# Another merge of the step lists of two elements in a four-layer attention and expert kernel

**Profile.** One profiled execution on the slowest core, in us unless ns is written; L12 is line 12 of the kernel. 1 busy time (PEld: TensorE's weight loads), 2 busy tenths in 40 slices (PEclk: granted clock), 3 DMA queues, 4 the chain that ended last, 5 costly groups with the idle time before them and its releaser, 6 DMA issues.

```text
span 4831.1 us, 74385 instructions
## 1 busy us (share of the span) xinstructions
PE 4419.8 (91%) x29184; PEld 3356.5 (69%) x29184; DVE 2963.1 (61%) x7749; ACT 1931.5 (40%) x3134; POOL 111.7 (2%) x196
## 2 busy tenths in 40 slices
PE   7898998989989899898999989898998989999889
PEld 4675866758667596675966759667685666856768
DVE  6556676566665666656665566655676556655655
ACT  3424544243442435424354243542525425253242
POOL 0000000000000000000000000000000000000000
PEclk8998999989999899998999989999999999999999
DMA  2010510103101030010300103001030010200012
GB/s 92 1 42 5 205 36 8 35 22 119 36 14 38 18 123 27 14 38 27 114 27 14 38 27 114 27 14 38 27 114 27 14 38 27 114 27 14 29 44 101
DMA packets 51767, 228.09 MB, mean 47 GB/s; under 512 B 4832, under 2 KB 21216, under 8 KB 31584
## 3 DMA queue, kind: packets, MB, share of 16 engines
q1 hardware_dynamic: 51424, 223.33, 12.9%
HBM read 202.34 MB, written 20.97 MB: 46 GB/s over the span
## 4 chain that ended last, share of the span: by engine, by line
PE 78%; DVE 15%; ACT 5%; issue 2%; POOL 0%; DMA 0%; DVEq 0%; SPq 0%; ACTq 0%
PE w L518 17%; PE w L528 10%; PE o L664 10%; PE w L775 8%; PE w L785 7%; PE o L657 4%; PE w L508 4%; PE w L585 4%; DVE mx L1163 4%; PE w L635 2%; PE w L620 2%; PE w L568 2%; PE w L676 1%; PE w L638 1%; ACT pt_spread L934 1%
## 5 line engine op out<-in xcount | busy, mean ns | idle before, releaser
L1163 DVE TENSOR_REDUCE mx<-w 128x4 f32<-128x1024 f32 x512 | 607.9, 1221 | 123.7 <-PE w L568 100.8
L934 ACT ACTIVATE pt_spread<-w 128x1024 f32<-128x1024 f32 x512 | 519.9, 1024 | 290.7 <-PE w L585 256.3
L664 PE MATMUL o<-pt_spread,va 128*32 128x256 f32 x4096 | 530.8, 397 | 14.4 <-ACT pt_spread L934 13.1
L883 ACT ACTIVATE oth<-w,res 128x256 f32<-128x256 f32 x656 | 277.7, 472 | 623.4 <-PE w L775 447.3
L518 PE MATMUL w<-xnT,stream 128*128 128x256 f32 x1792 | 420.8, 382 | 7.3 <-DVE tmp L1127 3.5
L518 PEld LDWEIGHTS w<-xnT,stream 128*128 128x128 f32 x1792 | 336.5, 190 | 56.8 <-DVE tmp L1127 4.3
L775 PE MATMUL w<-qodd,va_hi 128*128 128x256 f32 x2048 | 349.1, 285 | 2.5 <-ACT oth L883 1.5
L664 PEld LDWEIGHTS o<-pt_spread,va 128*32 128x32 f32 x4096 | 202.2, 111 | 185.3 <-issue 48.3
L1133 DVE SCALAR_TENSOR_TENSOR x<-w,gate,x 128x256 f32<-128x256 f32 x512 | 224.1, 479 | 146.6 <-PE w L785 127.8
L568 PE MATMUL w<-ksp,qsp 32*128 32x256 f32 (+1 forms) x2048 | 266.0, 371 | 49.3 <-DVE mx L1163 23.0
L775 PEld LDWEIGHTS w<-qodd,va_hi 128*128 128x128 f32 x2048 | 285.2, 188 | 12.9 <-ACT oth L883 2.7
(11 more groups left out here) (269 smaller groups left out, 8304.9 us busy)
## 6 DMA issues: line engine op xcount, KB each, us to landing
stream_lo<-split SPq DMA_DIRECT2D x56, 1024.0 KB, 4.8
va_hi<-split SPq DMA_DIRECT2D x56, 1024.0 KB, 6.9
stream<-in_moe_dram SPq DMA_DIRECT2D x80, 384.0 KB, 3.1
stream<-in_resident_dram SPq DMA_DIRECT2D x8, 2048.0 KB, 7.6
raw<-in_moe_dram SPq DMA_DIRECT2D x8, 1024.0 KB, 6.4
split<-va_hi SPq DMA_DIRECT2D x8, 1024.0 KB, 8.6
split<-stream_lo SPq DMA_DIRECT2D x8, 1024.0 KB, 10.5
stream<-in_resident_dram SPq DMA_DIRECT2D x8, 1024.0 KB, 4.7
```

Of the source, the lines that this page charges most:

```text
L664: mm = pe.matmul(o[g:g + 32, 0:T], by_heads(plan, s)[:, kt, plan.v_of(h), :], p[:, a * 512 + kt * T:a * 512 + (kt + 1) * T], start=(kt == ...
L883: h = act.activation(dst[:, c, :], w[:, c * T:(c + 1) * T], func, bias=bias[:, c:c + 1], **more)
L934: act.activation(exp_buffer(plan.name + ".exp", s, u), w[:, :], ACT.Exp, scale=scale).then_inc(S["s_P"], 1)
L1163: dve.tensor_reduce(mx[s][:, :, 2 * u:2 * u + 2].rearrange("p t a -> p a t"), w[:, :].rearrange("p (a t k) -> p a t k", a=2, t=TT), AX_X, ...
```

**Old kernel.**

- time, median of 3 runs: 4833.92 us (4832.86 to 4836.56)
- the profiled execution: its time, its span: 4832.86 us, 4831.1 us
- mean granted TensorE clock: 0.954
- TensorE busy: 4419.8 us, 91%
- VectorE busy: 2963.1 us, 61%
- ScalarE busy: 1931.5 us, 40%
- GpSimd busy: 111.7 us, 2%
- instructions: 74385

**Task.**

```python
x = x + tanh(g_xattn[0]) * L0_xattn(layernorm(x), ctx, ...)   # 32 score maps of head size 8, differential
x = x + tanh(g_ffn[0])   * L0_ffn(layernorm(x), ...)          # small nets in three dependent cycles, a global gate
x = x + tanh(g_xattn[1]) * L1_xattn(ctx, layernorm(x), mask)  # 8 heads of 64, keys from context and x
x = x + tanh(g_ffn[1])   * L1_ffn(layernorm(x), ...)          # 8 routed + 2 shared experts
x = x + tanh(g_xattn[2]) * L2_xattn(layernorm(x), ctx, ctx)   # 16 heads of 16
x = x + tanh(g_ffn[2])   * L2_ffn(layernorm(x), ...)          # 16 heads of 8, then 8 experts
x = x + tanh(g_xattn[3]) * L3_xattn(layernorm(x), ctx, ctx)   # one head of 256
x = x + tanh(g_ffn[3])   * L3_ffn(layernorm(x), ...)          # fp8-quantized hidden layer
```

**Patch.** Only the string `ORDER` is another one. It holds the same steps of the same lists, each list in its own order; how they are merged differs. The first 44 characters are the same, and so is a stretch of two lines in the middle (from the attention of the third layer's second part in the fourth pass to the start of the fifth pass); the lines behind that stretch differ in few characters, and all the others are merged anew. Since buffers and semaphore values are derived from the merged list, they follow it. The diff, three lines from each end of the string:

```diff
@@ -212,42 +212,42 @@
 ORDER = (
-    "B718B18IHB11B8II88I8I88888I8888888I88I8II1B8I8I0I0II55I0I0I50II50I50505I0I50A5A50FA5F050505050A52F5AF50AFAFAFAFAFFAF0FAA"
-    "0FAFAFAF0F06F6066A00200AA00A0A70G00200AG0A0GAC0A0G2CAA0AHA0A0AA00C00A00000A00AA0AA00C5A500AA5A5AA0AA0AA5A50AAA50A5A5FA5A"
-    "FAF0FAAF030FFAAFF0F0A00AD00A00A00AAA0H0AA0AA0AA00AA730A0A00AA00AA0A303DA8D0A0A0AAD0000A0A000A00AA00AA00A505A0A50A50A5A05"
...
-    "C00A05AA055A0A5AA0505AA0AAA5AAA05A5AA5FFAAFF0FA00AFFAAFF0F0A00A300A7003A0AA0ADAA00AA00AA00AA00AA00AA00AHA0A033AD00AA0ADD"
-    "00A00A0A000A00AA00AA0A05A05A5A0A0A5500AA505AA5FAF5AFA0FF0AAFAF07F00F00A00A00H0A0AA00AAA0A000A0AA0A00AA550AA05A0A50A5050A"
-    "55AA5FA0FAF0AF0A0FA0FA4FF0F0AHAAEAA0AAA0A7A0A00A0AA0A00A0A0A0AA0A00A00EAA0040A0A0AA00AA00AA0AA0A"
+    "B718B18IHB11B8II88I8I88888I8888888I88I8II188I0IBI0I5I50I050I5I0II5I05050I5I0A550A50FFAAFA50F5AF05AFA50FF0AFAFFA52A5FAF5A"
+    "FAF0AFFFA007A0A026606A0A060GAG0AG0CA0AGH0C00A020C00A00C0A2A0A00AA000A0A000A0A0000AA00505AA0A50AAA505A5A50AA0AAA5A5A5A70A"
+    "0FFAAF0AF0F0AFFAA00FF0F0HA0A03A0DAAA0A3AA0A0A00AA03A0A0A0A00A0A0A0AD03DAAD008AA0AA000A0A00A00A00A008AA0AA050A5A0A5A05050"
...
+    "0A005A0A50AA5A5AA5AA0A5AA0A050AA55A5AAFFAAF0AF0AF7FFAA0FF0F0A00A300A00DA0A0AA0H0AA3A0A0AA00AA0AA0A00A00AA0303AA0A00ADA0A"
+    "D0D000A0A000A0AA00AA00A50A5A05A0A5A05050AA55A75AFA0FA0F0AFAFAFA0F0F0F0A00H0AA00000A00000AAAAA0A0AA05A0A5A0A50A5A05AA0505"
+    "A57AA5FAF0AFA0F0AF0AF0AFFF0A0AAAA0AHAA0AA0A04A0A0A0A0EA0A00A0A4A0A00A00EA0A00A0A0AA0A0A0A0A0AA0A"
 )
```

More of the change, by code:

```diff
@@ L214 @@
 ORDER = (
-    "B718B18IHB11B8II88I8I88888I8888888I88I8II1B8I8I0I0II55I0I0I50II50I50505I0I50A5A50FA5F050505050A52F5AF50AFAFAFAFAFFAF0FAA"
-    "0FAFAFAF0F06F6066A00200AA00A0A70G00200AG0A0GAC0A0G2CAA0AHA0A0AA00C00A00000A00AA0AA00C5A500AA5A5AA0AA0AA5A50AAA50A5A5FA5A"
-    "FAF0FAAF030FFAAFF0F0A00AD00A00A00AAA0H0AA0AA0AA00AA730A0A00AA00AA0A303DA8D0A0A0AAD0000A0A000A00AA00AA00A505A0A50A50A5A05"
-    "05A55A0A0AFA0FAFAF0F70A0AF0A00FF0F00HA000AA00A00A0AA8AA0A0A05A05AA0A5A05A50AA05A05A5A5AF7AFAFI0AFA0FAFA0004FFF49A0AAEAA0"
@@ L219 @@
[L219 to L230, removed]
@@ L231 @@
-    "0AAD03A3A80AA00AA0D0800A000A0A00AA00AA0A0505A0A50A50A5A0505A5A5AA0FAF70A0FAFAFAFAF0F0F00A00H0A0A000A000000AAAAA0A0AI05A0"
+    "B718B18IHB11B8II88I8I88888I8888888I88I8II188I0IBI0I5I50I050I5I0II5I05050I5I0A550A50FFAAFA50F5AF05AFA50FF0AFAFFA52A5FAF5A"
+    "FAF0AFFFA007A0A026606A0A060GAG0AG0CA0AGH0C00A020C00A00C0A2A0A00AA000A0A000A0A0000AA00505AA0A50AAA505A5A50AA0AAA5A5A5A70A"
+    "0FFAAF0AF0F0AFFAA00FF0F0HA0A03A0DAAA0A3AA0A0A00AA03A0A0A0A00A0A0A0AD03DAAD008AA0AA000A0A00A00A00A008AA0AA050A5A0A5A05050"
@@ new lines @@
+    "5A0A55AA5FAF0AFA0FAFAFA70FF00F00HA00A0A0000A00000A0AAAA0A0AA500AA50AA50A50A50A5A055A5A0AFAFAFA0FA0FA0F70AFFHF9AEEAB0AAA0"
+    "4491A0AAI0A901BA0AA90AA009A0A09A00IA091A0A180988A88A880BB88780108IAA000I08808A880HIB08AAI0880A08II08AI0A05050505AI05I0I5"
+    "I0I55I0505050I5I0IAI5IIAI050A5I0AAA5F5AF5AFAF0AFAFAFAF20FAFAFA0F0AFAFAFAF06F6F607A6000AH02AA000AG00AGAG0C0AGA0A00A0AC00A"
+    "AA0C0A2000CA00A0A0A0A00020A0A055A00A50A5AA0A5A5A0A5AA0AA5A5A5A0F0AFAF7F0AA0FFF0A0A0FF0F0A0AD03A003AAAA00AA0AA0AAH0A0A0AA"
@@ new lines @@
+    "0AA00AA00A3030AD0A00A0AAD00DA00A00A00A0A00A0A05A50A05AA0A550A050A5A5AA5F0F8A0AFAFA0FAFA070FF0F0A00A00A00AA0H000AAA00AA0A"
+    "A08A0A0A50A50A5A05A0A5050A55A5AFA0FAF0IAF7A400F0FAA4IF0F1F0AA1AA0AEH1E0A0AAB0A18BAB88A80A808A8A8B0I8A808A808IA0808A8I0IA"
+    "A0A80I870IA001IA0A00AH080880A0BA0II0A0AII00AI50A05050505A050IA5I50I50505I0505I0I505I50AI5IAA5AFAFAF0AFAFAFAF0AF0AF0FAFAF"
+    "AFAF2A0FAF6FF06060A60A0AH00A0A0G0A0GAG0AG07AC00A02AA0C00AA20CA00A0200A0A00A000CA00A05A5A0050A5A055A05AA0A5AAAAAAA5A5AA0F"
@@ new lines @@
+    "0F0AAFFAAFFA0FAFF0F073A0A0D0A00AAAA00AA00AA00AA00A00A00AA0AHA0A0303A3D0A0A0AA0A0ADD00A0A0000A0AA00AA0A05AA0A5A050A5050AA"
+    "505A5AFA5FIAFA0FA0FFA7AF0FF000AH0000A0A00A0A0A0A0A000A0A0A05A05A05A05AA0A5AA0A550IA558AAF0AF07FA0A0FA40FA8FA4F0F10HF1AEA"
+    "1A1AA0A8EBAA088A8B80B8ABIAI80808A0AI8A0A80IA880AI0I0A0IA8A880A8008A00A8A0700A0I0880A01A0II00A0AI0I0I50I505H0IA55I00505AB"
+    "5I05A5005IIA0A55I0I05AA50A0FFA55AF25AFAFAFAF0AFAFFA0FFA00AFAFAFAF06FF670A660200A0A00A00AG0AA0CG0AG0GAC0A0A0A0AAA002A0C00"
@@ L232 @@
+    "0200A00A00A0H0A0A00CAA5A05A0AA55005A50A5AA50AAAAA5A5A0AF00AFAFFAFAFFAAFF0F00A0A3A0D073A00A3AA00HAA0AA000A00A0DA0A00ADA30"
+    "A0A0AA0AA0A00AA0A000000000ADA00A0AA8500AA50A5A05AA05AA5005A5A5AAFA0FA80FA07FAFAFAF0F0F00A00H0A0A000A000000AAAAA0A0AI05A0"
     "5AA05A0A5AA05AA5I00A55A57AFA0FAFA00F40A0FAFA41FF0F0A1AAEA1AH01A8EBABA880A8A0B8A80808BA808IA8I08IA80IAIA08AI0IAI08A0808A0"
     "A80A00A7HAB0800A0I08I00A1A08I0A0IA000I5I05I0505IA05050A50I5055050IA50I505A0AI5I0A55AA5FAFAFA0FAFA2FAF0AF0AFFAFAFAF0A7FA0"
-    "6FA0F6F06F06000200AA0C00A00CA00AG000AGA0GACHCAG0A2A000A0A0A0AA2A000A00AA0A0AA0505A05A0AA5A5050A5AAAA0AAA55A5AA0FFAA0FFAF"
@@ L235 @@
[L235 to L246, removed]
@@ L247 @@
-    "A0AI5I0A0A55AFA5FAFAFAFA0FAFAF0AFF0A0FAF2AFAF06AFA0FF20F6A060602AAH0A007A0G00AGA0GA0CG0A0A0A0CA2A0A0A0ACA000A0000A0A0A00"
-    "C00A05AA055A0A5AA0505AA0AAA5AAA05A5AA5FFAAFF0FA00AFFAAFF0F0A00A300A7003A0AA0ADAA00AA00AA00AA00AA00AA00AHA0A033AD00AA0ADD"
-    "00A00A0A000A00AA00AA0A05A05A5A0A0A5500AA505AA5FAF5AFA0FF0AAFAF07F00F00A00A00H0A0AA00AAA0A000A0AA0A00AA550AA05A0A50A5050A"
-    "55AA5FA0FAF0AF0A0FA0FA4FF0F0AHAAEAA0AAA0A7A0A00A0AA0A00A0A0A0AA0A00A00EAA0040A0A0AA00AA00AA0AA0A"
+    "6FA06FF06F06000020AA00C0A00CA00AG000AGA0AGCHCAG0A2A000A0A0A0AA2A000A00AA0A0AA0505A05A0AA5A5050A5AAAA0AAA5A5A5A7F0F0A0AFF"
@@ new lines @@
+    "AFAFAF0AFF0F00AH30A0A30DA0AAA00AA00A00A00AA0AA0AA00AA00A0A30DAA300AA0DAA0000D00A0A00000A80AA50A0A50A5A05A0A5A50A05A5A5IA"
+    "A0FA80FFA0AF7IAFA0FA000FF000F00A0H0A0A00A0A00AAA0AA00A5A05A0A5A05A0A50A50AA5547A5A0AF0AF00AFA40FAFAFAF01F0F1AEA1A1AA8H0A"
+    "8EA8A0AB0A808AA08A808A80A80A0A808BA0A08A08A8070A00BBIA0AI108IAII0HA08A0AI0A0B88A00AI08800I050AI5II50050I5I0I5I50I5005A5I"
+    "05I05I0AI5500I50A55A50AF2AFAFAFAF7AFA0FAF0AFFA2FAFAFA0F06FAAC6FF06F006A002AA0A00A0AG0GAG0GA0CA0A00A0A0A0A0AA20CA000A0H00"
@@ new lines @@
+    "0A000A0CA0005A5A0A0A5A05A0AAA5A5A0A5AAA05A5A5AFAF0FA0FA0AFFAFA0F000FF0A0A003A7003A0HAA3A0AA0AA0A3A0A0DA00A0A0AA0AA0A0A0A"
+    "ADA0DAD00A0IA0AI00A000000A00AA0A0A5500A5A0A5A500A50A55A5AFA0FAF80A0FAFAFAF0F007F0A00A00A00000A008A0H0AAAA0A00AA505A0A5A0"
+    "5A0A50A50AA554A75A0AFA0FA0FA0F0AF4AFAF10FEHFEABAA0A1A0118A0A88A8BAB80A808A8BIA80A0A808IA8I08A08A0I0IA0IA0IAI0A880A00A08A"
+    "00HB0880A870A10A0II00A8IIA0I0A50A05050I5A050I5I05I050I55I0505A0A55I0I050AA55AF5AFAF0AFAFAFAFAFAF0FA0FA0FAF2AFAFA06FFF60A"
@@ new lines @@
+    "6760020A0A000AAG000AGA0GAGACA000A0AA0AC0A020AC002000A0AH000A00A0A0C0A50A5A5A0A5AA0A5A5AA0AA0A5A0A55A5AF0A0FAF07FAFAFFAAF"
+    "0F0F30A0A0D0A003A003AAA00AA0AA0AA00AA00AA00AA00HA003AD0AA00AADAD0A000AA0000A00AA00A00AI505A0A5AA0A55A005A0A55A5F07AA0FAF"
+    "AFA0FAF0A0F0F0000F00A00HAA000A000AAAIA0AA0AA50A05A0A5A50A05A05A0A554A5AAFAF08AF070FAA08F0AFAF4F0F101A0A1EAA1HEA8B0A8AA0A"
+    "B8A088ABB8I08A08AIA0A808I08A80IA8AI0A80IA0A80II08A00A00HAB8AI07A0AI80A0A108A0A00880005I0I5050I5I05I05II050A50IA55050A50I"
@@ L251 @@
+    "50I5I05A0A255A57FFAAFAFAFAFA0FAFA0FFAF02A0FAFAFA0FAF66F06F0600A02AA0A00AG00G0A0A0A0GCAGA0H020A0ACAAA0A0CA000A000A0A0000C"
+    "0A005A0A50AA5A5AA5AA0A5AA0A050AA55A5AAFFAAF0AF0AF7FFAA0FF0F0A00A300A00DA0A0AA0H0AA3A0A0AA00AA0AA0A00A00AA0303AA0A00ADA0A"
+    "D0D000A0A000A0AA00AA00A50A5A05A0A5A05050AA55A75AFA0FA0F0AFAFAFA0F0F0F0A00H0AA00000A00000AAAAA0A0AA05A0A5A0A50A5A05AA0505"
+    "A57AA5FAF0AFA0F0AF0AF0AFFF0A0AAAA0AHAA0AA0A04A0A0A0A0EA0A00A0A4A0A00A00EA0A00A0A0AA0A0A0A0A0AA0A"
 )
```

**Outcome.** Change in run time: +1.3%.

The new order takes 4896.70 us (median of 4 runs, 4892.24 to 4897.80) against 4833.39 us (4832.65 to 4836.56) of the old one beside it: a ratio of 1.0128, 95% interval 1.011 to 1.0145, so 63 us slower.

What follows compares the result with a forecast made beforehand. The prediction took TensorE to bound the kernel, busy 4419.8 of 4831.1 us. Its terms gave 4834 - 18 - 4 = 4812 us, taken as 4817 because a permutation also lengthens some waits, with a range of 4770 to 4862.

Steps and rivals of the forecast that it cites:

- what can move: Whole kernel: permuting the list can move only the 411 us in which TensorE stands idle and its granted clock.
- reserve read from a spread: Six mostly rewritten stretches: same-step merges differ by some 8 us a stretch, so 3 us gain in each, 18 us.
- 4 us in the last pass: Last stretch, 53.4 us idle: the last layer's four context steps stand more evenly among dependent steps, saving 4 us.
- The other side: One element's dependent steps side by side: TensorE idles, clock 0.93 more often, time 4880; slower by over 0.2%: chance 0.30.

Runs made afterwards that it cites:

- run 20: Not a run's label but a count: the old kernel, unchanged, run twenty times on one chip, took 4820.84 to 4843.28 us.

**Why the prediction was wrong.**

**Right: what can move.** The prediction said that a permutation can only move TensorE's idle time and its clock. The change is 54.6 us more idle and 8.7 us more busy time, which sum to the 63.3 us of the span; the number of matmuls is the same.

**The main cause.** The new merge makes TensorE wait more often for results of VectorE and ScalarE: 54.6 us more idle time, which with 8.7 us more busy time makes the 63.3 us of the span. It is spread over all of the kernel that was merged anew, 43 us of it in waits under 2 us each. Waits of over 0.15 us that one of these two engines ended are 580 against 525, and 43.9 us more. That it is the local order, stretch by stretch, is shown: with the new string in the first 1995 characters alone the kernel took 45 us more, with it in the rest alone 13 us more, and the ratios multiply to that of the whole change (1.0127 and 1.0128); in a stretch merged alike in both (but for two swaps) the idle time is 22.3 and 22.1 us; and one stretch of 213 characters with idle time of 7.0 us under the old merge and 18.2 under the new had 18.1 when the first 1995 characters were new, 17.4 when it alone was, and 7.0 when only characters behind it were. Of its 11.1 us some 0.8 come from where the windows are cut. No single kind of wait carries it. Score steps whose PSUM buffer a maximum still held waited 12.3 us more, products behind their exponential 11.6 us, turned maxima 7.3 us; with the maxima of VectorE cut from 1.22 to 0.69 us the two orders stayed 56.5 us apart.

**The step that failed: reserve read from a spread.** The prediction took two windows of 604 us, with 42.0 and 49.7 us of idle, for two merges of nearly the same work, called the 8 us between them a measure of what order can gain, and gave the new merge 3 us of gain in each of six windows, 18 us. Two things are wrong in it. A window of fixed times holds whatever work falls into it: in the kernel after, which is 63 us slower, the same two windows read 45.0 and 50.0 us. And a spread says how far order matters, not on which side another order falls. The old order already idles only 411 us in 4831, and in the block looked at only 7.0 us in 237; from there a re-merge of 213 characters had little to gain and lost 11.1 us. In that block the two strings hint at the sign: the new one has the next pass's first steps among the expert matmuls, and leaves the last layer's dependent steps next to each other, where TensorE then waited 1.82, 1.02, 1.11 and 1.53 us. This is a reading and not shown, for putting such steps back there did not bring idle time back: with seven of them the block idled 21.8 us, and 17.9 with a norm moved too, against 17.4 without them.

**Missed: 4 us in the last pass.** It was expected that context steps placed more evenly in the last pass save 4 us. The last 1050 of TensorE's 29184 matmuls, the same work in both kernels and with these steps in it, took 7.5 us more under the new order, 1.9 of them idle time and the rest busy time, at a granted clock of 0.97 instead of 1.00. Before and after:

```profile
4674.60:4831.00 156.40, 142.94 (x1052) 131.69 (x1050) 83.16 (x234) 47.34 (x107) 0.14 (x2) 1.00 0.26 98
4730.40:4894.30 163.90, 148.58 (x1051) 136.58 (x1050) 84.12 (x241) 47.45 (x107) 0.10 (x1) 0.97 0.25 94
```

How much of it those steps make was not tried alone.

**The other side.** The prediction's way to slower named dependent steps of one element side by side, and priced it by the clock at 4880 us, which its own range, up to 4862, left out. Its first half, more idling of TensorE, is what was found. The price was too low and in the wrong coin: the mean clock hardly moved (0.954 to 0.953, worth the 8.7 us of busy time), the waits themselves cost the rest. A hundredth of mean clock, priced at 48 us, was worth 41 us of busy time when the maxima of the old order were halved (0.954 to 0.964). The Trainium skill, "TensorE: Matmul & The Clock Gate", in its section of terms, puts the penalty of throttled time at that time multiplied by one minus the share of pulses passed; at 1.2 of 2.4 GHz that is half of it. The trace agrees: 17.5 us more at the lower level, 8.7 us more busy time. With VectorE's maxima halved in the old order it was rather less than half: 100.5 us less at the lower level, 41.1 us less busy time.

**A filler has to be ready on every engine.** Putting seven steps of the next pass back between the last layer's steps, but behind both norms on VectorE's list, made a wait of 5.32 us; moving one norm by a few places made it 1.31 us. The Trainium skill, "Perfetto Trace Analysis", in the section on the TensorE instruction, calls the vector, scalar and GpSimd engines strict FIFO; this pair of runs agrees for VectorE: the split of the query that TensorE waited for started at 1834.87 us, right behind the norm, and at 1829.98 us with the norm moved behind it. The idle time of the block fell by 3.9 us, from 21.8 to 17.9; the kernel's time fell by some 6 us, within overlapping intervals.

Left open: which single placements make the idle time, in the block and in the 43 us outside it; and whether an order exists that beats the old one.

**What to carry to other kernels.**

- Compare two orders at places where both have done the same steps, not at equal times. Here the idle time of a stretch of 240 us under one and the same order was reproduced to 0.1 us, of stretches of 290 to 315 us to 1 or 2 us, of the long ones (1700 and 2290 us) to some 3 us, and the sum of the stretches gives the whole.
- A busy engine at 91% with no long wait is no sign of reserve. Before a re-merge is credited with a gain, look for what fills the time of each dependent chain in the old order, and whether it still stands there in the new one, on the list of each engine that the filler needs.
- A local change under about 15 us in 4800 is judged by the idle time of its stretch first: the time of the whole kernel may say nothing of it.

**What the runs showed of the hardware that was not expected.**

- The clock of a stretch comes out differently under one and the same order, by about as much as a local loss. With 213 characters new the block took 12.8 us more and the whole kernel 0.8 us more (medians), while the last stretch, whose order was the old one, had 2100.6 us of PE busy time instead of 2108.4. The same kernel, run 20 times on one chip, took 4820.84 to 4843.28 us with mean clocks of 0.951 to 0.955. The Trainium skill, "TensorE: Matmul & The Clock Gate", section "The HAM clock gate", says that the same kernel's count of slow matmuls varies from run to run with the gate's phase at the start; that only the phase differs here was not shown.
- With fewer waits the clock came out higher in one pair and not in another. With the maxima halved in the old order the idle time fell by 39 us, and TensorE's busy time fell too, by 41 us (4419.8 to 4378.7), at a granted clock of 0.964 instead of 0.954; the kernel became 76 us faster where 35 to 50 had been expected from the waits alone. One of its four runs had a clock of 0.924 all the same and took 4804.50 us. And between the old and the new order, 54.6 us of idle time apart, the clock differed by 0.001 only. So idle time alone does not set it; what does was not shown.
